# Loading the second X block ahead of the next weight unit in a two-layer Strassen-Winograd kernel

### Which function is being tuned?

```python
# layer 0
h = einsum('bsd,brd->bsr', x, lora_A_w[itok_B_6_15])          # rank 16
y = x + einsum('bsd,od->bso', x, base_weight) + base_bias \
      + einsum('bsr,bor->bso', h, lora_B_w[itok_B_6_15])
# layer 1
out = y + einsum('bsi,boi->bso', y, L1_cond_weight[itok_B_3_7])
```

### What was edited?

- In the ring the "x" entries of step n now stand ahead of unit n + 1 and its "+"; SyncE loads them in that order, and ScalarE and VectorE cast and form X ahead of the sum of unit n + 1.
- The rank-16 LoRA matmuls of two blocks (m - 1 and m) are issued together behind the second one's base matmuls.
- Layer 1's raw buffer of a unit is given by turn(r): the fifth buffer is left out of the first round, and unit 4 takes the first buffer again. The order of the loads at layer 1's begin changes, the parts of the last Y22 and Y12 are made two units later, and the copy of product P1 of the first sequence is made behind that of Q5.
- The first quarter of the first X unit is issued by ScalarE's queue ahead of the ids, not by SyncE, and the identity follows the first weight quarter at once.

```diff
@@ -133,18 +133,18 @@
     def part_step(j, quarter):
 
         if j == NP - 1:
-            return unit(j, ENDS[quarter], 3) + (5, 5, 3, 5)[quarter]
+            return unit(j, ENDS[quarter], 3) + (5, 5, 5, 7)[quarter]
         return unit(j, ENDS[quarter], 3) + (5, 5, 5, 9)[quarter]
 
 
 
     ring = [("w", 0)]
     for n in range(NU):
+        ring.extend(("x", pp, g) for pp, g in fills_at.get(n, ()) if pp % 7 in FORMED)
         if n + 1 < NU:
             ring.append(("w", n + 1))
             if summed(*at[n + 1][:2]):
                 ring.append(("+", n + 1))
-        ring.extend(("x", pp, g) for pp, g in fills_at.get(n, ()) if pp % 7 in FORMED)
     place_of = {key: e for e, key in enumerate(ring)}
     n_summed = list(itertools.accumulate(int(summed(*at[n][:2])) for n in range(NU)))
     n_plus_i = list(itertools.accumulate(int(plus_i(*at[n])) for n in range(NU)))
...
@@ -352,10 +352,19 @@
             o = (2 * c + h) * CW
             return out[b, i * SH:(i + 1) * SH, o:o + CW].rearrange("(m p) o -> p m o", p=P)
 
+        def turn(r):
+
+
+            return r if r < NR - 1 else r + 1
+
+        def n_r_loaded(r):
+
+            return turn(r) // NR + (0 if turn(r) % NR == NR - 1 else 1)
+
         def n_r_added(r):
 
-            return sum(1 for s in range(r % NR, r + 1, NR)
-                       if s % 16 >= 12 or (s % 16 < 8 and s % 4 in (0, 2)))
+            return sum(1 for s in range(r + 1) if turn(s) % NR == turn(r) % NR
+                       and (s % 16 >= 12 or (s % 16 < 8 and s % 4 in (0, 2))))
 
         block = ctx.enter_context(nc.Block())
...
@@ -456,18 +465,19 @@
                     for r in range(UK):
                         sp.dma_start(raw_of("w", 0)[:, part_of(r)], quarter(0, 0, 0, 0)[:, part_of(r)]
                                      ).then_inc(w_part_loaded[r] if r < LAST else raw_loaded[0], 16)
-                        sp.dma_start(xa[0][:, part_of(r)], x_units[0, 0, :, part_of(r)]
-                                     ).then_inc(x_part_loaded[r] if r < LAST else xa_loaded[0], 16)
                         if r == 0:
                             sp.dma_start(eye[:, :], ident).then_inc(eye_loaded, 16)
+                        else:
+                            sp.dma_start(xa[0][:, part_of(r)], x_units[0, 0, :, part_of(r)]
+                                         ).then_inc(x_part_loaded[r] if r < LAST else xa_loaded[0], 16)
                     load_x(0, 1)
                 else:
+                    for pp, g in fills_at.get(n - 1, ()):
+                        if pp % 7 in FORMED:
+                            load_xb(pp, g)
                     load_w(n)
                 if n == 0:
                     sp.wait_ge(ids_loaded, 32)
-                for pp, g in fills_at.get(n - 1, ()):
-                    if pp % 7 in FORMED:
-                        load_xb(pp, g)
                 for pp in range(1, 7 * NP):
                     for g in range(2):
                         if pp % 7 not in (P6, Q3) and n == step_after(fill_step(pp - 1, g)):
...
@@ -486,12 +496,13 @@
             def load_r(b, p, i, weight):
 
                 r = raw_unit(b, p, i)
-                if r >= NR:
-                    d, o = (r - NR) // 16, FROM_RAW[(r - NR) % 16 // 4]
+                if r >= NR - 1 and turn(r) != 2 * NR - 1:
+                    e = turn(r) - NR if turn(r) < 2 * NR - 1 else turn(r) - NR - 1
+                    d, o = e // 16, FROM_RAW[e % 16 // 4]
                     if o == E_P7:
-                        sp.wait_ge(k_lo_done, 28 * d + 4 * o + (r - NR) % 4 + 1)
+                        sp.wait_ge(k_lo_done, 28 * d + 4 * o + e % 4 + 1)
                     else:
-                        sp.wait_ge(t_summed, 12 * d + (r - NR) % 16 + 1)
+                        sp.wait_ge(t_summed, 12 * d + e % 16 + 1)
                 elif r < 2:
                     wait_free(len(ring) + (r - len(ring)) % 4)
                 elif r == 2:
...
@@ -546,16 +557,16 @@
             load_t(0, 3, weight)
             keep_y(NP - 1, Y22, 0)
             keep_y(NP - 1, Y12, 0)
+            load_r(0, E_Q3, 0, weight)
             load_r(0, E_Q3, 1, weight)
-            load_r(0, E_Q3, 2, weight)
             load_y(0, E_Q5)
             load_r(0, E_P1, 3, weight)
             keep_y(NP - 1, Y22, 1)
             keep_y(NP - 1, Y12, 1)
+            load_r(0, E_Q3, 2, weight)
             load_r(0, E_Q3, 3, weight)
+            load_y(0, E_Q3)
             store_parts(NP - 1, Y22)
-            load_r(0, E_Q3, 0, weight)
-            load_y(0, E_Q3)
             store_parts(NP - 1, Y12)
             for b in range(NB):
                 if b > 0:
...
@@ -786,6 +797,7 @@
                         act.wait_ge(w_used, unit(j, Q5, 2 * c + 1) + 1)
                     nc.scalar.copy(rows_of(v5, c, 2 * h, 2), in_halves(ps[2 * c + h][:, :, :])).then_inc(v5_copied, 1)
 
+            act.dma_start(xa[0][:, part_of(0)], x_units[0, 0, :, part_of(0)]).then_inc(x_part_loaded[0], 16)
             act.dma_start(ids[0:1, 0:NB], ids_lora).then_inc(ids_loaded, 16)
             act.dma_start(ids[0:1, NB:2 * NB], ids_weight).then_inc(ids_loaded, 16)
             act.dma_start(bias[:, :], bias_cols).then_inc(bias_loaded, 16)
...
@@ -820,11 +832,11 @@
                     hi_a(*h_at[n])
                 if n > 0:
                     hi_w(n)
-                if n == h_before(1, 1) + 1:
-                    hi_h(1)
                 for pp, g in fills_at.get(n, ()):
                     if (pp, g) != (0, 0):
                         hi_x(pp, g)
+                if n == h_before(1, 1) + 1:
+                    hi_h(1)
                 if n + 1 in b_at:
                     hi_b(b_at[n + 1])
...
@@ -896,7 +908,9 @@
                     hi_y(f // 7, f % 7)
                 if v >= 4 and i in (1, 3):
                     d, o = (v - 4) // 28, (v - 4) % 28 // 4
-                    if o in (E_P1, E_Q5, E_Q3, E_Q4):
+                    if d == 0 and o == E_Q5:
+                        take(0, E_P1, i // 2)
+                    if o in (E_P1, E_Q5, E_Q3, E_Q4) and (d, o) != (0, E_P1):
                         take(d, o, i // 2)
 
         @block.vector
...
@@ -1070,11 +1084,6 @@
                     lo_a(*h_at[n])
                 if n > 0:
                     lo_w(n)
-                if n == h_before(1, 1) + 1:
-                    add_h(1)
-                    lo_h(1)
-                if n + 1 < NU and summed(*at[n + 1][:2]):
-                    sum_w(n + 1)
                 if n == 0:
                     dve.wait_ge(bias_loaded, 16)
                 for pp, g in fills_at.get(n, ()):
...
@@ -1082,6 +1091,11 @@
                         if pp % 7 in FORMED:
                             form_x(pp, g)
                         lo_x(pp, g)
+                if n == h_before(1, 1) + 1:
+                    add_h(1)
+                    lo_h(1)
+                if n + 1 < NU and summed(*at[n + 1][:2]):
+                    sum_w(n + 1)
                 if n + 1 in b_at:
                     lo_b(b_at[n + 1])
                 part(n)
...
@@ -1216,14 +1230,16 @@
                         nc.tensor.matmul(bank, wh[:, r, o], xl[:, r, :], start=False, stop=False, skip_group_check=True)
                         mm = nc.tensor.matmul(bank, wl[:, r, o], xh[:, r, :], start=False, stop=last,
                                               skip_group_check=True)
-                    if lora:
+                    if lora and m % 2 == 1:
                         t = 8 * j + B_OF[p] + c
-                        if m == 0:
+                        if m == 1:
                             pe.wait_ge(b_hi_done, t + 1)
                             pe.wait_ge(b_lo_done, t + 1)
                             pe.wait_ge(h_lo_done, 2 * (2 * j + (0 if p in (P2, Q3) else 1) + 1))
-                        mm = nc.tensor.matmul(bank, b_rows[t % 2][:, o], h_rows[0 if p in (P2, Q3) else 1][:, :],
-                                              start=False, stop=True, skip_group_check=True)
+                        for w in (m - 1, m):
+                            mm = nc.tensor.matmul(ps[2 * c + m // 2][:, w % 2, :], b_rows[t % 2][:, w * P:(w + 1) * P],
+                                                  h_rows[0 if p in (P2, Q3) else 1][:, :], start=False, stop=True,
+                                                  skip_group_check=True)
                     if ends and m == 1:
                         mm.then_inc(two_summed, 1)
                 mm.then_inc(w_used, 1)
```

More of the change, by code:

```diff
@@ L503, in load_r @@
                 k, h = {E_P1: (0, 0), E_Q3: (1, 1), E_P2: (1, 0), E_P7: (0, 1)}[p]
-                sp.dma_start(k_raw[r % NR][:, :], w1_unit(weight, k, h, i)).then_inc(r_loaded[r % NR], 16)
+                sp.dma_start(k_raw[turn(r) % NR][:, :], w1_unit(weight, k, h, i)).then_inc(r_loaded[turn(r) % NR], 16)
             def load_t(b, i, weight):
@@ L675, in add_i @@
                 r = raw_unit(b, p, i)
-                pool.wait_ge(r_loaded[r % NR], 16 * (r // NR + 1))
```

(25 more changed lines are left out.)

### Where does the old version spend its time?

The page is one execution under the profiler, slowest core; times in us unless marked ns, Lnnn a source line. Parts: engine busy times, 40 slices in busy tenths (PEclk is TensorE's granted clock), DMA queues, the critical chain, the costliest instruction groups (busy, mean ns, idle before and its releaser), DMA issues.

```text
span 2570.7 us, 26669 instructions
## 1 busy us (share of the span) xinstructions
PE 2533.7 (99%) x11136; PEld 2093.1 (81%) x11136; DVE 1656.3 (64%) x970; ACT 971.3 (38%) x631; POOL 162.6 (6%) x165
## 2 busy tenths in 40 slices
PE   8989899999999999999999999999999999999999
PEld 7878688888888888888887888888888888888887
DVE  4556655555555555456568777777767776776774
ACT  4232123322233223323225454544545445453542
POOL 0001000010000000000000101001010010101000
PEclk9999999999999999999999999999999999999999
DMA  7678984656645565556568876949687695967854
GB/s 258 240 296 280 330 300 158 221 206 212 210 179 204 207 211 190 199 185 227 182 242 285 269 251 210 337 148 332 207 241 267 191 346 166 301 222 234 290 180 131
DMA packets 134523, 600.59 MB, mean 234 GB/s; under 512 B 15748, under 2 KB 33284, under 8 KB 82436
## 3 DMA queue, kind: packets, MB, share of 16 engines
q1 hardware_dynamic: 103664, 529.64, 56.5%
q0 software_dynamic: 30592, 69.24, 12.4%
q10 hardware_dynamic: 148, 0.01, 0.0%
HBM read 489.76 MB, written 109.05 MB: 233 GB/s over the span
## 4 chain that ended last, share of the span: by engine, by line
PE 92%; DVE 4%; DMA 3%; ACT 1%; issue 0%; SPq 0%; POOL 0%; DVEq 0%; POOLq 0%; ACTq 0%
PE ps L1308 15%; PE ps L1311 15%; PE ps L1310 15%; PE ps L1215 14%; PE ps L1216 14%; PE ps L1217 14%; PE ps L1225 1%; DMA raw<-in_x_units 1%; PE ps L1169 1%; PE ps L1168 1%; DMA y_parts<-t 1%; DVE w_lo L906 0%; DVE xa L925 0%; DVE h_rows L954 0%; DMA w_made<-raw 0%
## 5 line engine op out<-in xcount | busy, mean ns | idle before, releaser
L1215 PE MATMUL ps<-x_hi,w_hi 128*128 128x512 f32 x1776 | 692.9, 390 | 18.0 <-DVE x_lo L930 17.9
L1308 PE MATMUL ps<-w_hi,yc_hi 128*128 128x512 f32 x1792 | 697.3, 389 | 4.3 <-DVE w_lo L1093 3.5
L1311 PE MATMUL ps<-w_hi,yc_lo 128*128 128x512 f32 x1792 | 697.1, 389 | 0.0
L1310 PE MATMUL ps<-w_lo,yc_hi 128*128 128x512 f32 x1792 | 697.1, 389 | 0.0
L1217 PE MATMUL ps<-x_hi,w_lo 128*128 128x512 f32 x1776 | 692.4, 390 | 0.0
L1216 PE MATMUL ps<-x_lo,w_hi 128*128 128x512 f32 x1776 | 692.4, 390 | 0.0
L906 DVE TENSOR_TENSOR w_lo<-raw,w_hi 128x2048 fp32r<-128x2048 f32 x111 | 254.2, 2291 | 295.1 <-ACT w_hi L718 294.9
L718 ACT CAST w_hi<-raw 128x2048 fp32r<-128x2048 f32 x111 | 212.1, 1913 | 531.6 <-PE ps L1217 277.4
L1215 PEld LDWEIGHTS ps<-x_hi,w_hi 128*128 128x128 f32 x1776 | 334.4, 188 | 88.4 <-ACT w_hi L718 11.2
L1308 PEld LDWEIGHTS ps<-w_hi,yc_hi 128*128 128x128 f32 x1792 | 336.3, 188 | 75.2 <-issue 4.3
L1311 PEld LDWEIGHTS ps<-w_hi,yc_lo 128*128 128x128 f32 x1792 | 336.3, 188 | 70.0
(11 more groups left out here) (78 smaller groups left out, 1466.6 us busy)
## 6 DMA issues: line engine op xcount, KB each, us to landing
k_raw<-in_weight_units SPq DMA_DIRECT2D x76, 1024.0 KB, 7.3
raw<-in_base_units SPq DMA_DIRECT2D x71, 1024.0 KB, 6.9
raw<-w_made SPq DMA_DIRECT2D x56, 1024.0 KB, 5.1
y_in<-y_parts SPq DMA_DIRECT2D x112, 512.0 KB, 6.7
raw<-in_weight_units SPq DMA_DIRECT2D x52, 1024.0 KB, 6.5
xa<-in_x_units SPq DMA_DIRECT2D x39, 1024.0 KB, 6.9
raw<-in_x_units SPq DMA_DIRECT2D x32, 1024.0 KB, 6.8
T<-in_weight_units SPq DMA_DIRECT2D x32, 1024.0 KB, 11.2
```

Source lines behind the costliest of these rows:

```text
L1215: nc.tensor.matmul(bank, wh[:, r, o], xh[:, r, :], start=first, stop=False, skip_group_check=True)
L1308: nc.tensor.matmul(bank, yh[:, k, s], kh[:, r, :], start=(starts and r == 0), stop=False, skip_group_check=True)
L1310: nc.tensor.matmul(bank, yh[:, k, s], kl[:, r, :], start=False, stop=False, skip_group_check=True)
L1311: mm = nc.tensor.matmul(bank, yl[:, k, s], kh[:, r, :], start=False, stop=(stops and r == UK - 1), skip_group_check=True)
```

### How long did it take before?

| what | value |
|---|---|
| median time of three runs | 2570.91 us |
| profiled execution | 2572.33 us, its span 2570.7 us |
| granted TensorE clock, mean | 0.996 |
| PE busy | 2533.7 us (99%), 11136 matmuls |
| DVE busy | 1656.3 us (64%) |
| ACT busy | 971.3 us (38%) |
| weight cast L718, 128x2048 | 1913 ns each |
| w_lo L906, 128x2048 | 2291 ns each |
| x cast L730, 128x2048 | 1909 ns each |
| x_lo L930, 128x2048 | 2289 ns each |
| sum of a weight unit L915, 128x2048 | 2.29 us |
| difference of an X block L925, 128x2048 | 2.29 us |
| identity added to a unit on POOL, L622 | 1.29 us |
| loads of 1 MB, issue to landing, median | 6.8 to 7.3 us |
| from 120 to 150 us | PE busy all the time, 135 matmuls |
| idle before x_lo-bound matmuls (L1215) | one wait between 130 and 180 us of 7.1 us, one between 180 and 900 us of 10.8 us |

### What did the forecast say?

TensorE was taken to bound the kernel, with about 37 us to win. X part 17 to 21 us, LoRA 1.8, layer 1's begin 2 to 4 and identity 0.42 made about 22 us: 2549 us expected, between 2543 and 2562.

### Did it help?

Faster: a run takes 1.2% less time than it did.

The kernel after the change took 2540.86 us (median, 2540.35 to 2541.28), the kernel before 2572.26 us beside it: a ratio of 0.9877 with a 95% interval of 0.986 to 0.9894, 31.4 us less. The span of the profiled execution fell from 2570.7 to 2539.6 us. The forecast said faster, but 2549 us and no less than 2543: the gain was larger than the range allowed.

A forecast was written before the change was run, and what follows sets the result against it.

The forecast's parts named there:

- second wait for x_lo: TensorE's 10.8 us wait at L1215 for the second X block: at least 8 us of it would go.
- its first sentence: TensorE bounds the kernel, busy 2533.7 of 2570.7 us: only about 37 us of waits, start and end to win.
- the X part: X loaded into a buffer freed one unit earlier and formed before the next sum: 17 to 21 us less.
- The clock term: Slow clock behind the two x_lo waits comes back: 2.7 us behind the second, about 1 us behind the first.
- The LoRA rows: LoRA matmuls behind two blocks give h_rows 2.7 us more lead, removing waits of 0.2 us each, 1.8 us in all.
- Layer 1's begin: w_lo waits of 3.5 us, with about 1 us of issue, mostly go as VectorE splits later: 2 to 4 us.
- The first loads: At the kernel's start the identity is issued 0.42 us earlier, without the X part before it.
- What was held back for new waits: Some of the about 22 us in all may be kept by new small waits; no size given.
- The strongest rival: Next unit's "+" load waits for w_lo, 14.8 us chain against 10.9 us unit: 2576 us; slower at 0.03.

### Why was the prediction right in kind and its range too high?

**The step that failed is the price put on the waits.** The forecast added up what TensorE's matmuls stood idle and took "about 22 us" of it; 31.4 us were won. For eight waits at the LoRA matmuls it had 1.8 us, and they were worth 4.6. For the begin of layer 1 it had 2 to 4 us, and it was worth 5.1. Of the second wait for x_lo, 10.8 us, it counted only 8, and all of it went. The same step stands in its first sentence, that only about 37 us were left to win: that is the span less the matmuls' busy time (2570.7 - 2533.7 us). At the 0.2266 us apart at which they follow each other in steady flow, 11136 matmuls take 2523.4 us, so 47 us were left, and 16 are left in the kernel after (span 2539.6 us).

**The main cause is the X part, and it needs both of its halves.** Put alone into the kernel before, the new place of X in the ring together with X ahead of the next sum on VectorE and ScalarE took it from 2572.35 to 2550.27 us: 22.1 of the 31.4 us. The forecast named this as the largest part and described its way rightly: the second X block was loaded only when this unit's w_lo had freed a buffer, 7.2 and 7.8 us on the chain, and TensorE waited 7.1 and 10.8 us for x_lo. In the kernel after, x_lo of the first place starts 15.4 us sooner and no such wait is left.

What the forecast did not say is how tied the halves are. With the new engine order but the old ring the kernel took 2584.65 us, slower than before: VectorE then stood for the X load with the sum behind it, and waits for h_rows (9.2 us) and w_lo (4.2 us) came on top of 17.3 us for x_lo. With the new ring but the old engine order it took 2560.61 us: then the second summand's load was the one that had to wait for w_lo, and X stood behind the sum, with x_lo starting at 169.3 us where the kernel before had 169.8. In these runs the order of the buffers and that of the instructions had to agree: the operand whose load was freed last had to be used last. Neither half does the work alone.

**The X part was sized 1 to 5 us too small: 17 to 21 us forecast, 22.1 us measured.** The forecast took 15 us or more from the waits and 3.7 us from the clock. It counted "at least 8" of the second wait's 10.8 us and did not say why no more; 8 us are about its X load (7.8 us). What it had not allowed for is that the split before that X would come sooner too. The split waits for a transfer (17.61 us from issue to landing), and SyncE issues that transfer as well, behind loads that the new ring frees sooner. It went out 14.4 us sooner (268.73 against 283.15 us), of which 8.7 us are time already won ahead of it (the kernel after has issued 1099 matmuls at 260.0 us, the kernel before at 268.7), and VectorE began the split at 284.28 instead of 301.30 us. An estimate from these rows: had the split come only those 8.7 us sooner, x_lo would have ended at 306.1 us and not at 297.8, and TensorE, which by its pace needed it at 303.5 us (322.98 - 10.8 - 8.7), would have waited some 2.6 us. That is about what the forecast left out. The clock term was about right, with 4.0 us (1.3 and 2.7 us) against 3.7: the granted clock was 0.89 and 0.83 in the two stretches before and 1.00 after, and behind the wait that ended at 172.2 us the matmuls came 0.43 us apart for 2.7 us, against 0.23 us otherwise. The Trainium skill, TensorE: Matmul & The Clock Gate, "HAM oscillation — how this bites in real kernels", says that waits for data can make the array fall back to its slow clock, whose cost comes on top of the wait; the trace agrees, with 4 us on top of 18.

**The LoRA rows: 1.8 us forecast, 4.6 us measured.** The forecast priced eight waits of 0.2 us by the idle time of the matmuls. With that part alone undone the kernel took 2545.5 instead of 2540.9 us. In steady flow the matmuls start 0.23 us apart and are shown 0.39 us long, so 0.16 us of a late start lie hidden under the one before, and the matmuls' row shows a short gap only in part. In the row of the weight loads, 0.19 us each, they don't overlap, and the gap shows whole. Groups of PE's weight loads in the kernel before (busy us, mean ns, then idle before them); L1215 to L1217 are layer 0's matmuls, L1225 the LoRA ones, L1308 and its two neighbours layer 1's:

```profile
L1308 PEld LDWEIGHTS ps<-w_hi,yc_hi 128*128 128x128 f32 x1792 | 336.3, 188 | 75.2 <-issue 4.3 <-ACT w_hi L850 1.2
L1216 PEld LDWEIGHTS ps<-x_lo,w_hi 128*128 128x128 f32 x1776 | 334.5, 188 | 69.5
L1215 PEld LDWEIGHTS ps<-x_hi,w_hi 128*128 128x128 f32 x1776 | 334.4, 188 | 88.4 <-ACT w_hi L718 11.2 <-issue 8.0
L1225 PEld LDWEIGHTS ps<-h_rows,b_rows 128*128 128x128 f32 x128 | 24.2, 189 | 9.7 <-issue 5.0
L1168 PEld LDWEIGHTS ps<-x_hi,a_rep 128*128 128x128 f32 x128 | 24.0, 188 | 5.0
```

Every load is idle some 0.04 us before it in steady flow (69.5 us for 1776, 5.0 us for 128). What a group has over that is near what its waits cost. L1225: 9.7 - 5.0 = 4.7 us, measured 4.6. For the two long waits the gain over the matmuls' own row is small: L1215 has 88.4 - 69.5 = 18.9 us, the matmuls' row 18.0, and with the 4.0 us of slow clock they make 22.9 and 22.0, measured 22.1. These readings were made after the runs, and no run was forecast by them. The Trainium skill, Perfetto Trace Analysis, "Identifying the Most-Contended Engine", says that the matmuls' busy share is no good measure of how near a kernel is to its bound, and that the busy share of the weight loads is one of two to use instead. The trace agrees as to the first, with 37 us left by the busy time where 47 are left by the pace; as to the second it shows little, as both shares rose by one point (98.6 to 99.5% and 81.4 to 82.4%).

**Layer 1's begin: 2 to 4 us forecast, 5.1 us measured.** The mechanism was right: with the old begin put back alone, the kernel took 2545.94 us, and VectorE again split u only after a transfer of 9.3 us, with w_lo behind it. The size was off for the same reason. The weight loads of L1308 were idle 75.2 - 69.9 = 5.3 us more than in steady flow (69.9 being the mean of the two other groups of that layer, 70.0 and 69.7); the matmuls' rows said 4.3 us. Which of the edits at that place does it (the later split, the buffer left out, the order of the loads, the later copy) was not tested.

**The first loads: 0.4 us forecast, nothing measured.** The forecast took an earlier issue of the identity for an earlier start. With the old loads put back alone the time was 2541.16 against 2540.86 us and the span 2539.5 against 2539.6 us. The issue did come sooner (1.34 against 1.81 us), but the identity is not what GpSimd waits for then: it waits for the ids too before its first addition, they now go out behind X's quarter, and in the kernel after it is they that release it:

```profile
6.66 1.31 POOL L674 TENSOR_TENSOR raw<-raw,eye 128x128 f32<-128x128 f32 x2 [6.07 <-DMA ids<-in_ids_weight]
```

Nor is an earlier first matmul an earlier end. With the old loads the first matmul came 1.16 us sooner and TensorE was three matmuls ahead at 20 us, but it then stood until the second unit's w_lo was done at 21.58 us, and at 30 us both kernels had issued 85.

**What was held back for new waits was not needed.** The terms of the sum came to 21 to 27 us and "about 22 us" was forecast, in case small waits came. TensorE had no new wait. The strongest rival, that the second summand's load would now be gated by this unit's w_lo and its chain of 14.8 us would not fit into a unit of 10.9 us, described a gate that is really there: the kernel that summed before it formed X, with the new ring, took 19.8 us more. With X formed first, VectorE spends that load's time on X's subtraction and x_lo, and 0.56 us of wait was left at the first place.

Undone one by one, the parts are worth 4.6, 5.1 and 0 us, and the X part alone 22.1 us, 31.8 us in all for 31.4 us measured. So the parts add up to within 1 us, and nothing of size is left unexplained.

### What carries over to other kernels?

Price a short wait of TensorE by the idle time of its weight loads over that of a like group in steady flow: for eight waits the matmuls' own idle time gave 1.8 us and the weight loads' 4.7, where 4.6 were measured. Behind a long wait add what the matmuls took over their full pace: two waits of 18 us in all cost 22.1, of which 4 were slow clock. When several kinds of loads share a ring of buffers, write down for each load which use frees its buffer, and order the engine's program so that the load freed last is used last; changing only the ring or only the program left 20 us of the gain behind or lost all of it and more. A wait that looks fixed, such as that for a store, can move when the store is issued from the same queue behind loads that are reordered: here it went out 14.4 us sooner, 5.7 us more than the time already won.

### What was not expected of the hardware?

The moment at which the matmuls went over from 0.43 to 0.23 us apart at the start did not follow the first matmul. It came at 11.5 us in the kernel before (first matmul at 8.51 us), but at 13.6 us with the X part alone, which has the same start (8.04 us), at 13.5 us with the old first loads (7.51 us) and at 14.2 us with the old begin of layer 1 (8.20 us). The kernel before had 7 matmuls at the slow spacing, the one with the X part alone 13. Each kernel was profiled once, so a start that is 1 us sooner or later can't be judged from these profiles, and a difference of under 1 us between two of them should not be put down to a change of the first loads. The Trainium skill, TensorE: Matmul & The Clock Gate, "What's actually happening", says that the number of slow matmuls at the start changes from run to run of one kernel; the runs here agree as far as two kernels with the same first loads can show it, with 7 and 13.
